# A transformer tower on one core: the first attention's queries, keys and values from 16-bit high and low parts

## The edit

The second product of the feed-forward now writes features 64 to 191 into one bank (128 rows) and features 0 to 63 into another (64 rows), instead of twice 96. ScalarE copies each bank, scaled by a power of two, into a 16-bit high part, and VectorE writes the rest, bank times scale minus high part, as the low part. The bias of the feed-forward is no longer added there: a new task `qb` multiplies it with the 32-bit weight (four columns for queries and keys, a row of 192 for the values), and the sum with the attention's own bias is added when queries, keys and values are drained. The weight is split into a high and a low part as well (`qkv_hl`), which takes its maximum, a gathered scale and eight small scalings. Each query, key and value block is five 16-bit products instead of two 32-bit ones: three that need features 64 to 191 alone (`upper`), and two that need the stacked high and low parts of features 0 to 63 (`lower`). Three banks are opened with their `upper` products before the first `lower` one. The weight arrives in four transfers and the bias in three more. The value tiles are stored in another order, and GpSimd's sums of the residual with the biases wait for a later signal.

```diff
-    t += ff1("ff1", 0)[:5] + stack("xT", 1) + ff1("ff1", 0)[5:] + ff1("ff1", 1)[:1] + red("w2") + ff1("ff1", 1)[1:]
+    t += ff1("ff1", 0)[:5] + [("qb",)] + stack("xT", 1) + ff1("ff1", 0)[5:] + ff1("ff1", 1)[:1] + red("w2") + ff1("ff1", 1)[1:]
...
-COLUMNS = {"w1": (12, 14), "w2": (14, 15), "win": (0, 2), "mix": (16, 19), "x2_0": (19, 20), "x2_1": (20, 21), "xn": (5, 6),
+COLUMNS = {"w1": (12, 14), "w2": (14, 16), "win": (0, 2), "mix": (16, 19), "x2_0": (19, 20), "x2_1": (20, 21), "xn": (5, 6),
...
-        qkv_sb = sb("qkv_sb", [CH, CHUNKS, 3 * D])
+        qkv_sb = sb("qkv_sb", [128, 2, 3 * D])
+        feature_bias = sb("feature_bias", [128, 2, 2])
...
+        qkv_hl = x2[:].bitcast(F16).rearrange("p t n -> p (t n)")[:, 0:4 * 3 * D].rearrange("p (z c n) -> p z c n", z=2, c=2)
...
-            sp.dma_start(qkv_sb[:], qkv_w).then_inc(s["dma_qkv"], 16)
+            for p in (0, LOW):
+                sp.dma_start(qkv_sb[p:p + LOW, 0, :], qkv_w[0:LOW, 0, :]).then_inc(s["dma_qkv"], 16)
+            sp.dma_start(qkv_sb[0:CH - LOW, 1, :], qkv_w[LOW:CH, 0, :]).then_inc(s["dma_qkv"], 16)
+            sp.dma_start(qkv_sb[CH - LOW:128, 1, :], qkv_w[:, 1, :]).then_inc(s["dma_qkv"], 16)
+            sp.dma_start(feature_bias[0:LOW, 0, :], cols[0:LOW, 12:14]).then_inc(s["dma_qkv"], 16)
+            sp.dma_start(feature_bias[0:CH - LOW, 1, :], cols[LOW:CH, 12:14]).then_inc(s["dma_qkv"], 16)
+            sp.dma_start(feature_bias[CH - LOW:128, 1, :], cols[0:CH, 13:15]).then_inc(s["dma_qkv"], 16)
...
             layer_norm_rstd(0)
             pool.wait_ge(s["dma_rows_late"], 16)
-            pool.wait_ge(s["yt0_ready"], 1)
+            pool.wait_ge(s["mixa_ready"], 1)
             pool.wait_ge(s["x1_ready"], DUOS)
             for u in range(DUOS):
...
-            def feed_forward_out(h):
-                bank = full(act, "ff2", h, 1)
-                act.activation(yt[:, 1, half(h)], bank[0:CH, :], ACT.Identity, bias=cols_sb[0:CH, 13:14],
-                               scale=pw[0:CH, 13:14]).then_inc(s["yt1_ready"], 1)
+            def feed_forward_high(h, c):
+                bank = full(act, "ff2", h, c)
+                n = 128 if c == 0 else LOW
+                act.activation(xt[0:n, 1 - c, half(h)], bank[0:n, :], ACT.Identity,
+                               scale=pw[0:n, 13:14]).then_inc(s[f"yh{c}_ready"], 1)
...
-                act.activation(qt[:, 1, half(h)], bank[0:CH, :], ACT.Identity, bias=qk_bias[:, 0:1],
-                               scale=DH ** -0.5).then_inc(s["qt1_ready"], 1)
+                act.activation(qt[:, 1, half(h)], bank[0:CH, :], ACT.Identity, bias=qk_bias[:, 1:2],
+                               scale=pw[0:CH, 15:16]).then_inc(s["qt1_ready"], 1)
                 bank = full(act, "k", h, 1)
                 for j in range(2):
                     ins = act.activation(km[:, 1, j, half(h)], bank[0:CH, :], ACT.Identity,
-                                         bias=qk_bias[:, 1 + j:2 + j], scale=const_sb[0:CH, 128 + j:129 + j])
+                                         bias=qk_bias[:, 4 + j:5 + j], scale=pw[0:CH, 2 + j:3 + j])
...
             gelu("ff1", 0, cols_sb, pw[:, 12:13], pw[:, 17:18], second_half, highs={4: (1,), 5: (3, 5)})
             act.wait_ge(s["dma_ff2"], 16)
             act.wait_ge(s["wscale_ready"], 4)
-            high_weights(ff2_hl, wide_out[:], pw[:, 18:19])
+            high_weights(ff2_hl, wide_out[:], pw[:, 51:52])
             gelu("ff1", 1, cols_sb, pw[:, 12:13], pw[:, 17:18])
-            feed_forward_out(0)
+            feed_forward_high(0, 0)
+            act.wait_ge(s["dma_qkv"], 7 * 16)
+            high_weights(qkv_hl, qkv_sb[:], pw[:, 52:53])
+            feed_forward_high(0, 1)
             act.wait_ge(s["kb_ready"], 1)
             qk_out(0)
@@ -575,9 +589,10 @@
             act.activation(win16, win_sb[:], ACT.Identity, scale=sca[:, 2:3])
             act.activation(wout16, wout_sb[:], ACT.Identity, scale=sca[0:CH, 3:4]).then_inc(s["wint_ready"], 1)
             exponentials(0, (0, 1))
+            feed_forward_high(1, 0)
             copy_score(0, 2)
             exponentials(0, (3, 2))
-            feed_forward_out(1)
+            feed_forward_high(1, 1)
             copy_score(0, 5)
             exponentials(0, (4, 5))
...
-            bound_of_hidden(pw[:, 5:6], pw[:, 7:8], amg[:, 12:13])
+            bound_of_hidden(pw[:, 5:6], pw[:, 57:58], amg[:, 12:13])
...
@@ -894,46 +907,59 @@
                     bank = full(dve, "xT", 1, 1)
                     dve.tensor_copy(xt[:, 0, half(1)], bank[:, 0:HALF // 2].bitcast(F16)).then_inc(s["xtb_ready"], 1)
                     dve.wait_ge(s["dma_ff2"], 16)
-                    dve.tensor_reduce(amc[:, 14:15], wide_out[:], AX.XY, ALU.max,
+                    dve.wait_ge(s["dma_qkv"], 7 * 16)
+                    dve.tensor_reduce(amc[:, 14:15], wide_out[:], AX.XY, ALU.max, apply_absolute_value=True)
+                    dve.tensor_reduce(amc[:, 15:16], qkv_sb[:], AX.XY, ALU.max,
                                       apply_absolute_value=True).then_inc(s["amax_part"], 1)
+                    bank = full(dve, "qb")
+                    dve.wait_ge(s["dma_rows_late"], 16)
+                    dve.tensor_tensor(qkb[:], bank[0:CH, 0:4], cols_sb[0:CH, 14:18], ALU.add).then_inc(s["qb_ready"], 1)
+                    dve.tensor_tensor(value_bias[:].rearrange("p (t n) -> p t n", t=2), over(bank[:, 8:8 + D], 2),
+                                      over(row["v_b"], 2), ALU.add).then_inc(s["qb_ready"], 1)
                 if m == 3:
                     gathered("w2")
-                    powers(amg[:, 14:15], pw[:, 18:19], pw[:, 10:11])
-                    dve.tensor_scalar(pw[:, 13:14], pw[:, 10:11], pw[:, 9:10], None,
+                    dve.tensor_copy(pw[:, 48:50], amg[:, 14:16])
+                    link(dve.tensor_scalar(pw[:, 50:51], pw[:, 5:6], amg[:, 14:15], float(F), ALU.mult, ALU.mult))
+                    powers(pw[:, 48:51], pw[:, 51:54], pw[:, 54:57])
+                    dve.tensor_scalar(pw[:, 13:14], pw[:, 54:55], pw[:, 9:10], pw[:, 53:54], ALU.mult,
                                       ALU.mult).then_inc(s["wscale_ready"], 1)
             split_hidden(pw[:, 17:18], second_weights)
-            low_weights(ff2_hl, wide_out[:], pw[:, 18:19], "ff2w_ready")
+            low_weights(ff2_hl, wide_out[:], pw[:, 51:52], "ff2w_ready")
             split_hidden(pw[:, 17:18])
-            def feed_forward_out(h):
-                bank = full(dve, "ff2", h, 0)
-                dve.tensor_scalar(yt[:, 0, half(h)], bank[0:CH, :], pw[0:CH, 13:14], cols_sb[0:CH, 12:13],
-                                  ALU.mult, ALU.add).then_inc(s["yt0_ready"], 1)
+            def feed_forward_low(h, c):
+                bank = banks[TASK[("ff2", h, c)] % BANKS]
+                dve.wait_ge(s[f"yh{c}_ready"], h + 1)
+                n, p, z = (128, 0, 2) if c == 0 else (LOW, LOW, 0)
+                dve.scalar_tensor_tensor(out=xt[p:p + n, z, half(h)], in0=bank[0:n, :], scalar=pw[0:n, 13:14],
+                                         in1=xt[0:n, 1 - c, half(h)], op0=ALU.mult,
+                                         op1=ALU.subtract).then_inc(s[f"yt{c}_ready"], 1)
...
                 bank = full(dve, "q", h, 0)
-                dve.tensor_scalar(qt[:, 0, half(h)], bank[0:CH, :], cols_sb[0:CH, 14:15], DH ** -0.5,
-                                  ALU.add, ALU.mult).then_inc(s["qt0_ready"], 1)
+                dve.tensor_scalar(qt[:, 0, half(h)], bank[0:CH, :], pw[0:CH, 15:16], qk_bias[:, 0:1],
+                                  ALU.mult, ALU.add).then_inc(s["qt0_ready"], 1)
                 between()
                 bank = full(dve, "k", h, 0)
                 for j in range(2):
-                    ins = dve.tensor_scalar(km[:, 0, j, half(h)], bank[0:CH, :], cols_sb[0:CH, 16:17],
-                                            const_sb[0:CH, 128 + j:129 + j], ALU.add, ALU.mult)
+                    ins = dve.tensor_scalar(km[:, 0, j, half(h)], bank[0:CH, :], pw[0:CH, 2 + j:3 + j],
+                                            qk_bias[:, 2 + j:3 + j], ALU.mult, ALU.add)
                 ins.then_inc(s["km0_ready"], 1)
             def values_out(h):
                 for u in (2 * h, 2 * h + 1):
                     bank = full(dve, "v", u)
-                    vb = row["v_b"].rearrange("p (g j d) -> p g j d", g=PAIRS, j=2)
-                    src = bank[:, 0:2 * D].rearrange("p (t g j d) -> p t g j d", t=2, g=PAIRS, j=2)
+                    vb = value_bias[:].rearrange("p (a j d) -> p a j d", j=2, d=DH)
+                    src = bank[:, 0:2 * D].rearrange("p (a j d) -> p a j d", j=2, d=DH)
                     for b in range(2):
                         for j in range(2):
                             p, q = slice(64 * b, 64 * b + 64), slice(64 * j, 64 * j + 64)
-                            bias = vb[p, :, j, :].unsqueeze(1).to_broadcast([64, 2, PAIRS, DH])
```

(101 more changed lines are left out.)

2 lines of the change are left out of this document (removed).

## The computation

```python
def ff(y):
    return jax.nn.gelu(y @ ff1_w + ff1_b) @ ff2_w + ff2_b      # 192 -> 768 -> 192

def sparse_attn(y):                                            # N = WIN = 64, dh = 16
    nW = N // WIN
    qkv = (y @ qkv_w + qkv_b).reshape(B, nW, WIN, 3, NH, dh)
    q, k, v = (qkv[:, :, :, 0], qkv[:, :, :, 1], qkv[:, :, :, 2])
    scores = jnp.einsum('bwqhd,bwkhd->bwhqk', q, k) * dh ** (-0.5)
    a = jax.nn.softmax(scores, axis=-1)
    o = jnp.einsum('bwhqk,bwkhd->bwqhd', a, v).reshape(B, N, D)
    return o @ proj_w + proj_b

x = einsum('bchpwq,dcpq->bhwd', patches, patch_w) + patch_b
x = _layernorm(x, ln_g, ln_b) + _sinusoidal_pe(N, D)
identity = x
x = sparse_attn(ff(x)) + identity
x = ff(x) + x
...                                                            # quantized attention, mixed feed-forward
```

## Where the time went without the edit

| | us |
|---|---|
| median of 3 runs | 279.02 |
| lowest and highest | 278.15, 280.0 |
| the profiled execution | 276.38 |
| its span in the trace | 274.6 |

### One profiled run, no edit

How to read it: one execution, slowest core, us unless ns; L and a number is a source line. 1 busy time by engine, 2 the same in 40 slices (tenths; PEclk the granted TensorE clock), 3 DMA queues, 4 the chain that set the end, 5 groups by cost and what they waited for, 6 DMA issues and landing times.

```text
span 274.6 us, 4411 instructions
## 1 busy us (share of the span) xinstructions
PE 198.4 (72%) x1716; PEld 133.9 (49%) x1716; DVE 214.8 (78%) x468; ACT 142.2 (52%) x211; POOL 49.2 (18%) x76
## 2 busy tenths in 40 slices
PE   8999799899899968999985633300576203694995
PEld 4995345366539967646773422200252002242595
DVE  1598999999958753789569989999888788897631
ACT  2035775244366263577333779789961313358700
POOL 6112001400110130200114000277000410370000
PEclk9999999999999999999999995555566555898899
DMA  7995002000000000000000000000000000000011
GB/s 258 411 332 198 1 2 86 0 0 4 0 1 2 2 0 2 2 0 2 0 0 4 0 0 2 1 1 0 0 2 0 0 1 2 0 0 0 2 53 61
DMA packets 4360, 9.87 MB, mean 36 GB/s; under 512 B 569, under 2 KB 2169, under 8 KB 4340
## 3 DMA queue, kind: packets, MB, share of 16 engines
q1 hardware_dynamic: 3908, 9.13, 9.5%
q10 hardware_dynamic: 432, 0.47, 0.5%
HBM read 8.81 MB, written 0.79 MB: 35 GB/s over the span
## 4 chain that ended last, share of the span: by engine, by line
PE 48%; DVE 35%; ACT 7%; issue 5%; POOL 2%; DMA 2%; SPq 0%; DVEq 0%; ACTq 0%; POOLq 0%
PE bank L1391 10%; PE bank L1402 10%; PE bank L1381 6%; PE bank L1484 6%; PE bank L1426 3%; DVE rsum L1203 3%; DVE stats L748 3%; DVE amc L1176 2%; PE bank L1669 2%; DVE amc L1102 2%; DVE rmax L1182 2%; PE bank L1548 2%; DVE xr L757 2%; PE bank L1531 2%; DMA x_sb<-in_x 2%
## 5 line engine op out<-in xcount | busy, mean ns | idle before, releaser
L1373 PE MATMUL bank<-const_sb,amc 128*128 128x128 f32 x19 | 5.0, 326 | 40.6 <-DVE amc L1211 17.2
L1402 PE MATMUL bank<-xt,ff_hl 128*128 128x512 f16 x120 | 27.3, 379 | 0.5 <-ACT xt L466 0.5
L1373 PEld LDWEIGHTS bank<-const_sb,amc 128*128 128x128 f32 x19 | 2.4, 146 | 43.2 <-DVE amc L1211 17.4
L485 ACT ACTIVATE pt<-bank,cols_sb,pw 128x512 f32<-128x512 f32 x24 | 18.1, 774 | 9.8 <-PE bank L1402 8.2
L824 DVE SCALAR_TENSOR_TENSOR hh<-pt,pw,hh 128x512 f16<-128x512 f32 x24 | 17.1, 747 | 3.2 <-ACT hh L475 2.8
L1402 PE MATMUL bank<-xt,fc_hl 128*128 128x512 f16 x60 | 15.0, 413 | 4.8 <-ACT xt L466 4.8
L1402 PEld LDWEIGHTS bank<-xt,ff_hl 128*128 128x128 f16 x120 | 11.3, 98 | 14.2 <-ACT xt L466 1.2
L1450 PE MATMUL bank<-wp_sb,x_sb 128*128 128x192 f32 x96 | 17.0, 337 | 0.2 <-DMA x_sb<-in_x 0.2
L1450 PEld LDWEIGHTS bank<-wp_sb,x_sb 128*128 128x128 f32 x96 | 16.3, 198 | 1.1 <-issue 1.1
L1484 PE MATMUL bank<-hh,ff_hl 128*96 128x512 f16 x72 | 16.1, 380 | 0.0
L1381 PE MATMUL bank<-yt,qkv_sb 96*96 96x512 f32 x32 | 14.2, 596 | 2.1 <-issue 1.1
(11 more groups left out here) (252 smaller groups left out, 513.6 us busy)
## 6 DMA issues: line engine op xcount, KB each, us to landing
x_sb<-in_x SPq DMA_DIRECT2D x7, 384.0 KB, 8.1
wide_in<-in_ff_w SPq DMA_DIRECT2D x1, 768.0 KB, 7.6
wide_in<-in_w_fc SPq DMA_DIRECT2D x1, 768.0 KB, 4.3
out<-xr SPq DMA_DIRECT2D x4, 192.0 KB, 2.0
wp_sb<-in_patch_w SPq DMA_DIRECT2D x2, 288.0 KB, 3.7
wide_out<-in_ff_w SPq DMA_DIRECT2D x1, 576.0 KB, 10.3
win_sb<-in_w_in SPq DMA_DIRECT2D x1, 576.0 KB, 15.4
wide_out<-in_w_proj SPq DMA_DIRECT2D x1, 576.0 KB, 3.5
```

What stands on the lines that cost most here:

```text
L485: act.activation(g32[:, n % PAIRS, :], bank[:, :], ACT.Gelu_apprx_tanh, bias=bias[:, m:m + 1], scale=scale).then_inc(s["g_ready"], 1)
L1373: ins = pe.transpose(bank[:, 128 * (j - a):128 * (j - a) + 128], amc[:, j:j + 1].to_broadcast([128, 128]), eye)
L1402: ins = pe.matmul(bank[:, :], w[:, z, c, 128 * m:128 * m + 128], xt[:, k, half(h)], start=n == 0, stop=n == len(products) - 1)
```

## Expected

TensorE carried the chain of waits, but VectorE had only 2.0 us idle. Of VectorE's added 6.0 us, about 4 pass on and 2.6 are hidden, leaving 1.5 to 2: 281.0 us predicted, range 275.5 to 285.0.

## Timing with the edit

Change in run time: +3.5%.

The changed kernel takes 289.25 us (median of 4, 287.49 to 292.2) against 278.97 us; the ratio is 1.0347, with a 95% interval from 1.0278 to 1.0415. It is slower by about 10 us, and outside the range given. The profiled execution took 290.55 us, with a span of 288.7 us. The two traces lie further apart than the medians, 288.7 - 274.6 = 14.1 us against 289.25 - 278.97 = 10.3 us, so a distance between two traces is not the cost of the change.

A forecast was written before the change was run, and what follows sets the result against it.

The forecast's parts named there:

- What TensorE saves: Queries, keys and values of both halves: 16-bit products save 7.0 us; with the bias products added, about 4.7 us net.
- The bias products: New TensorE work: 20 records of 32 bits at about 0.16 us each, 3.3 us in all.
- What VectorE pays: Maximum, low parts, bias sums and small scalings add 6.0 us to VectorE, nearly all ahead of the scores ending at 76 us.
- hid 2.6 us of them: Second half's copies end at 84.91 us but TensorE uses them only at 87.52 us, so 2.6 us of lateness are hidden.
- do not return: With VectorE behind, TensorE's shorter products do not win back the 1.5 to 2 us of VectorE's lateness left.
- Its rival for the faster side: VectorE's additions overlap waits that TensorE's shorter stages expose; most of 4.7 us remain, 274.8 us; faster by over 1%: 0.23.

## Looking back

### Why the prediction was wrong

The prediction was 281.0 us, with 275.5 to 285.0, for 289.25 us measured. It added up the work of the two engines, and most of that sum holds.

- **What TensorE saves: right.** Queries and keys were put at 4.5 us a half instead of 7.09 us, values at 1.7 us instead of 2.60 us. Where the clock was full, the twenty 16-bit matmuls of the queries and keys took 4.45 us and the values 1.65 us.
- **The bias products: right in length.** They were put at 3.3 us; they run from 30.39 to 33.92 us, 3.5 us. With them left out of the changed kernel the time was 287.04 us, 2.2 us lower, within the spread of the runs.
- **What VectorE pays: about right, partly by luck, as two misses cancel in part.** The forecast was 6.0 us of added work; VectorE's busy time rose by 219.8 - 214.8 = 5.0 us. The maximum (1.34 us) and the low part of the weight (1.41 us) came as forecast. Missed were the values' drains, now with a scale (3.44 us for eight instead of 2.95 us, so 1.0 us more in both halves), and, the other way, GpSimd's sums, which the change moves to a later place. Before, they ran beside a run of short VectorE operations, four of which took 3.3 us together and 0.8 us after the change; one of them took 0.82 us and takes 0.15 us:

```profile
47.20 3.85 POOL L397 TENSOR_TENSOR x1p<-x,rows_sb 128x384 f32<-128x384 f32 x4 [19.82 <-DVE yt L911]
...
47.38 0.82 DVE L984 TENSOR_TENSOR asp<-asp,aspb 27x1 f32<-27x1 f32 x1
```

```profile
55.20 0.15 DVE L1022 TENSOR_TENSOR asp<-asp,aspb 27x1 f32<-27x1 f32 x1
```

  The Trainium skill, "GPSIMD Engine Reference", section 1, lists GpSimd's SBUF interfaces as shared with VectorE, with contention for VectorE instructions with two SBUF inputs; this operation has two, and the two durations agree. No run moved these sums by themselves, so this cause is argued from the two traces.
- **The forecast from these terms: 1.4 us, not 1.5 to 2.** The prediction let 4 us of the added work pass on, hid 2.6 us of them and gave what is left as 1.5 to 2 us, where 4.0 - 2.6 = 1.4; the 281.0 us took the upper end. This slip is small beside the miss.
- **The step that failed: what happens where a shorter TensorE meets a later VectorE.** The prediction let VectorE's lateness pass on one for one, hid 2.6 us of it behind TensorE's work on the second half, and said that the shorter products "do not return" anything. But what should hide it were TensorE's queries, keys and values of the second half, and these had just become 2.63 + 0.95 = 3.6 us shorter. VectorE was also later than forecast: the second half's copies came 93.81 - 84.91 = 8.9 us later, not 4 us. With only the first wait filled by unused matmuls, so that the clock stayed up behind it, they came 4.8 us later; about half of the lateness thus went with the first wait and its low clock, in one trace of each kernel. TensorE had finished and stood idle. It was busy for 5.83 of the 10 us from 88 to 98 us, waiting for VectorE's drains of the second half, and from 98 to 114 us the granted clock was 0.50 instead of 1.00, so that the contexts took 5.27 us instead of 2.92 us. The prediction read the clock as 1.00 before the change and never asked what an idle TensorE would do to it. Its rival for the faster side had the same gap.

**The main cause, as the runs show it:** TensorE stood idle behind VectorE's queue in the second half, and the clock fell after it. With VectorE's drains of the second half put ahead of 3.2 us of weight preparation that is needed much later, ScalarE's drains moved in the same way, and no work removed, the kernel took 280.89 us, 8.4 us less than 289.25 us, and the clock was 1.00 from 88 to 114 us. The clock's share comes from filling the waits with unused matmuls, which leaves VectorE's work as it is: 283.28 us with both waits filled and 288.87 us with the first alone, which makes 5.6 us for the second. The rest of the 8.4 us, 8.4 - 5.6 = 2.8 us, would be the idle time itself, of which the trace has 10.00 - 5.83 = 4.2 us from 88 to 98 us; that split is argued from the difference of two kernels and was not measured by itself.

That the time saved by the shorter products is what became idle is argued, not shown. The kernel before, with its 32-bit products and 5.4 us of work added to VectorE, took 278.29 to 281.05 us in five of ten executions and 285.17 to 289.51 us in the other five. Its one trace, of 281.05 us, has TensorE busy for all of the 10 us from 88 to 98 us, but an idle 1.48 us ahead of the second half's queries, with a mean clock of 0.72 from 76 to 82 us. So a low clock can come without the shorter products, and whether lateness alone brings what the longer executions lost is open. The changed kernel, with the shorter products as well, never took less than 287.49 us.

In the changed kernel's trace 0.50 followed both waits, and it was absent where the waits were filled. The Trainium skill, "TensorE: Matmul & The Clock Gate", Part 1, says of the gate that "the default state is throttled, and activity releases the throttle"; the trace agrees as to the fall. On the way back it asks for caution: the clock stayed at 0.50 while the busy column read 12.00 of 12 us and 16.00 of 16 us, so a full busy column does not say that the clock is up.

What stays open: what the first wait (58 to 61 us) and the low clock behind it cost. By the medians it is nothing clear, 289.25 against 288.87 us with that wait alone filled, while the trace with it filled reaches the second feed-forward 4.2 us earlier than the changed kernel's. Why an execution has a low clock behind the bias products (0.50 from 34 to 36 us in the changed kernel's trace) and another has not (1.00 with the waits filled) was not tried. The 280.89 us with VectorE's drains put first and the 279.06 us of the kernel before lie within each other's spread, so it is not shown that anything of VectorE's extra work or the bias products is left to pay; the run that cut VectorE's work on the weight cannot tell, since it was 2.0 us late ahead of everything that was cut. Whether the same order would make the kernel before faster was not tried either.

### What to carry to other kernels

Before shortening a stage of one engine, look at who drains it: if that engine is as full, the time saved can turn into a wait, and on TensorE a wait can cost more than its length, because the clock behind it may be halved. When work is added to the draining engine, look in its queue for work that is needed much later and stands ahead of the drains; here moving two such operations, and ScalarE's beside them, was worth 8.4 us, more than the 2 x 3.6 = 7.2 us that TensorE's new products save. And read the clock line of the page beside the busy line: a TensorE that is busy for 16 of 16 us at 0.50 is not at its limit.

### What the runs showed of the hardware

- Thirty-four matmuls whose results nobody reads made a kernel 6.0 us faster, by keeping TensorE busy through waits on another engine.
- A low clock lasted for 12 us and more although TensorE was busy all the time in it, 12.00 of 12 us at 0.50; these stretches held values, scores of 32 rows and contexts of 34 columns as well as full matmuls.
- The mean granted clock goes with the times: 0.847 to 0.870 in the 20 executions of the kernel before that ran beside these experiments, 0.806 to 0.822 in the five of the changed one, 0.855 to 0.866 with both waits filled.
- A low clock also followed a short wait: in the kernel before with work added to VectorE, TensorE was idle for 1.48 us up to 78.20 us, and the mean clock from 76 to 82 us was 0.72.
- A VectorE operation on 27 x 1 elements took 0.82 us beside GpSimd's sums and 0.15 us without them.
